# First attention: the value products of a unit in two halves, in two slots

### What is the reference?

```python
def _L0_cond_ref(x, mask, Wq, Wk, Wv, b):
    def proj(W):
        y = jnp.einsum('oc,bct->bto', W, x)
        return y.reshape(B, T, H, Dh).transpose(0, 2, 1, 3)
    Q, K, V = (proj(Wq), proj(Wk), proj(Wv))
    att = jnp.einsum('bhqd,bhkd->bhqk', Q, K) * (1.0 / math.sqrt(Dh))
    att = att + b[0]
    m = mask[:, None, None, :]
    att = att * m + (1.0 - m) * NEG_INF
    att = jax.nn.softmax(att, axis=-1)
    y = jnp.einsum('bhqk,bhkd->bhqd', att, V)
    y = y.transpose(0, 2, 1, 3).reshape(B, T, C)
    return y.transpose(0, 2, 1)
...
x = x + _L0_cond_ref(x, cond_2048, L0_cond_Wq, L0_cond_Wk, L0_cond_Wv, L0_cond_b)
```

### What was edited?

The function that issues the value products takes the half of the keys, `kc`, and issues that half alone (four calls, 8 matmuls in the profile) instead of both. It is called in slot 2 for the first half (behind the transposes), and in slot 3 for the second (behind that slot's score products). Its waits are met at the first of the two calls; the signal to ScalarE comes at the end of the second.

```diff
-                def l0_outputs_t(u):
+                def l0_outputs_t(u, kc):
                     pe.wait_ge(probs0_t_ready, 4 * u + 4)
                     pe.wait_ge(v_copied, max(unit_batch(u) + 1, dense_before(u + 2, "v")))
                     pe.wait_ge(kq_copied, dense_before(u + 2, "kq"))
                     at_least(pe, y0_t_ready, u)
-                    for kc in range(KC):
-                        for j in range(4):
-                            i = mm(bank[6][32 * j:32 * j + 32, 0:N], v_batch[:, unit_batch(u) % 2, kc, 4 * unit_group(u) + j], probs0_t[:, (4 * u + j) % 8, kc], start=(kc == 0), stop=(kc == KC - 1), skip_group_check=True)
-                    i.then_inc(outputs0_t_ready, 1)
+                    for j in range(4):
+                        i = mm(bank[6][32 * j:32 * j + 32, 0:N], v_batch[:, unit_batch(u) % 2, kc, 4 * unit_group(u) + j], probs0_t[:, (4 * u + j) % 8, kc], start=(kc == 0), stop=(kc == KC - 1), skip_group_check=True)
+                    if kc == KC - 1:
+                        i.then_inc(outputs0_t_ready, 1)
...
                     if j == 2 and is_unit(u - 2):
                         l0_outputs(u - 2)
-                    if j == 3 and is_unit(u - 1):
-                        l0_outputs_t(u - 1)
+                    if j >= 2 and is_unit(u - 1):
+                        l0_outputs_t(u - 1, j - 2)
```

### What does the profiler show before the change?

The page is one execution under the profiler, slowest core; times in us unless marked ns, Lnnn a source line. Parts: engine busy times, 40 slices in busy tenths (PEclk is TensorE's granted clock), DMA queues, the critical chain, the costliest instruction groups (busy, mean ns, idle before and its releaser), DMA issues.

```text
span 1448.6 us, 62729 instructions
## 1 busy us (share of the span) xinstructions
PE 1080.0 (75%) x21233; PEld 817.5 (56%) x21233; DVE 1035.1 (71%) x5276; ACT 833.2 (58%) x4382; POOL 625.3 (43%) x1998
## 2 busy tenths in 40 slices
PE   3888888898967776767677676767676767777777
PEld 1343444444466666666666666656666646566665
DVE  1677767763278887888888888878888346666664
ACT  1577667764156665656566565656566046655564
POOL 2355545541045554545455454545455133333331
PEclk9999879969955555555555555555555568887776
DMA  7000000000000000000000000000000000000000
GB/s 286 8 1 2 2 1 2 2 2 1 0 3 0 1 1 1 1 1 1 1 1 1 1 1 1 1 1 1 1 1 1 1 5 8 7 7 7 7 7 11
DMA packets 10921, 14.00 MB, mean 10 GB/s; under 512 B 6036, under 2 KB 8728, under 8 KB 10648
## 3 DMA queue, kind: packets, MB, share of 16 engines
q1 hardware_dynamic: 10792, 12.67, 2.5%
HBM read 10.57 MB, written 2.10 MB: 9 GB/s over the span
## 4 chain that ended last, share of the span: by engine, by line
DVE 32%; PE 25%; issue 20%; ACT 15%; POOL 7%; DMA 1%; SPq 1%; DVEq 1%; POOLq 0%; ACTq 0%
DVE stage_base L1108 7%; DVE bank L1108 6%; DVE cubic L1108 6%; POOL qk_rstd L1015 6%; PE bank L454 6%; PE bank L433 4%; ACT bank L767 3%; DVE linear L1108 3%; ACT q_squared L773 3%; PE bank L518 3%; ACT tanh_hi L766 3%; PE bank L616 2%; DVE gate_sum L1118 2%; PE bank L680 2%; ACT h_split L755 1%
## 5 line engine op out<-in xcount | busy, mean ns | idle before, releaser
L537 PE MATMUL bank<-tanh_hi,coupling_parts 128*128 128x16 f16 x6144 | 249.8, 176 | 181.5 <-ACT tanh_hi L766 180.7
L537 PEld LDWEIGHTS bank<-tanh_hi,coupling_parts 128*128 128x128 bf16 x6144 | 203.3, 105 | 226.6 <-ACT tanh_hi L766 204.3
L1055 DVE TENSOR_REDUCE negmax<-bank 128x2 f32<-128x512 f32 x256 | 171.3, 689 | 95.6 <-PE bank L433 95.3
L766 ACT ACTIVATE tanh_hi<-bank 128x32 f16<-128x32 f32 x512 | 100.9, 197 | 220.7 <-DVE bank L1108 220.7
L708 ACT ACTIVATE probs_t<-bank 128x512 f32<-128x512 f32 x256 | 152.8, 601 | 100.1 <-PE bank L438 98.4
L537 PE MATMUL bank<-tanh_lo,coupling_parts 128*128 128x16 f16 x4096 | 185.6, 174 | 23.9 <-DVE tanh_lo L1147 23.7
L989 POOL TENSOR_TENSOR p_sum<-p_sum,p_term 128x32 f32<-128x32 f32 x384 | 107.6, 280 | 135.6 <-ACT p_term L781 135.6
L537 PEld LDWEIGHTS bank<-tanh_lo,coupling_parts 128*128 128x128 bf16 x4096 | 148.9, 104 | 26.1 <-DVE tanh_lo L1147 25.1
L1015 POOL TENSOR_TENSOR qk_rstd<-qk_mean,minus_half 128x32 f32<-128x32 f32 x16 | 86.8, 5427 | 95.5 <-DVE qk_mean L1248 95.5
L1147 DVE TENSOR_TENSOR tanh_lo<-bank,tanh_hi 128x32 f16<-128x32 f32 x512 | 97.8, 191 | 22.0 <-ACT bank L767 21.5
L1108 DVE SCALAR_TENSOR_TENSOR bank<-bank,stage_base 128x32 f32<-128x32 f32 x512 | 101.7, 199 | 7.6 <-issue 2.0
(11 more groups left out here) (163 smaller groups left out, 2967.2 us busy)
## 6 DMA issues: line engine op xcount, KB each, us to landing
mask_rows<-in_cond_rows_dram SPq DMA_DIRECT2D x4, 512.0 KB, 7.9
SEQ<-in_x_seq_dram SPq DMA_DIRECT2D x1, 2048.0 KB, 15.2
out_dram<-out_sb SPq DMA_DIRECT2D x16, 128.0 KB, 1.7
GI<-in_x_cbn_dram SPq DMA_DIRECT2D x3, 512.0 KB, 8.0
w_hh_sb<-in_w_hh_dram SPq DMA_DIRECT2D x1, 768.0 KB
w_ih_sb<-in_w_ih_dram SPq DMA_DIRECT2D x1, 768.0 KB
w_qkv_sb<-in_w_qkv_dram SPq DMA_DIRECT2D x1, 768.0 KB
GI<-in_x_cbn_dram SPq DMA_DIRECT2D x2, 256.0 KB, 4.3
```

The source lines that it names most:

```text
L537: mm = nc.tensor.matmul(bank[s%2][:, m*16:m*16+16], coupling_parts[:, w, k, m*128:m*128+128], src[:, s%2, k*16:k*16+16], start = (first an ...
L766: activation(tanh_hi[:, s%2], q_psum(s), ACT.Tanh).then_inc(tanh_hi_ready, 1)
L1055: nc.vector.tensor_reduce(negmax0[:, u % 2, :, j], bank[i % 3][:].rearrange("p (c k) -> p c k", c=KC), AXIS_X, ALU.max, negate=True).then_ ...
```

### How long did it take before?

| what | before |
| --- | --- |
| time, median of 3 runs | 1450.29 us (1443.02 to 1465.01) |
| the profiled execution's own time | 1450.49 us, span 1448.6 us |
| busy: TensorE, VectorE, ScalarE, GpSimd | 75%, 71%, 58%, 43% of the span |
| value products (L454), 100 to 290 us | 640 matmuls, 49.4 us busy, mean 431 ns |
| waits of the value products, 100 to 290 us | 9.0 us in 18 waits put down to L697; 4.2 us in 9 put down to L708 |
| score products (L433, L438), 100 to 290 us | 322 + 322 matmuls, 60.1 + 62.2 us busy, mean 291 ns each |

### What did the forecast say?

TensorE together with its waits was taken to set a unit of the first attention; 1450 us plus 14 us for exposed scores, other effects counted 0, gave 1464 us, 1452 to 1476 for 8 in 10.

### What happened to the run time?

New time over old: 1.083, so slower.

The changed kernel takes 1570.49 us (1567.27 to 1572.88, 4 runs) against 1453.74 us for the kernel before (1443.02 to 1465.01, 4 runs, taken with it): ratio 1.083, 95% interval 1.076 to 1.090. It is slower by 117 us, eight times what was forecast.

What follows compares the result with a forecast made beforehand.

Steps and rivals of the forecast that it cites:

- the first half of the value products starts where the whole block started: First attention, projection units: the first half, about 0.53 us, still waits for the copy; slot 3's scores follow in the open.
- this costs 0.33 us in each of 43 units: First attention, units 1 to 63 with a projection: exposed scores, 0.21 + 0.10 plus small change; 43 x 0.33 = 14 us.
- ScalarE and VectorE have gaps enough: First attention: both get slot 3's scores later but have gaps there, so neither gain nor further loss.
- the later stages are untouched: After the first attention: no change in time expected.
- the clock could only help: First attention: a looser rhythm might keep TensorE's clock up, giving back some 18 us over 250 us, for 1446 us.

### Why was the prediction wrong?

The main cause is TensorE's clock. The change puts the wait for the copy of a projection where TensorE has nothing else to do; with that gap in three units of four the clock stays at its lower level (0.50, 1.2 GHz) through nearly all of the first attention, and the kernel takes 1570 us instead of 1454 us. With two transposes issued a second time in the gap (same values, same place), and the rest of the change as it is, the clock came back (at the full level from 203 us to the end of the stage) and the kernel took 1467.89 us. With the same two transposes put behind the gap it took 1606.75 us.

- **That the first half of the value products starts where the whole block started, behind the copy of the projection, with slot 3's score products in the open behind it: right.** The trace after shows copy, 0.57 us of idle time, 8 matmuls, scores, 8 matmuls.
- **That this costs 0.33 us in each of 43 units: the right mechanism, sized too small.** I took the scores' 0.21 + 0.10 us and small change alone. At the full clock (in the kernel with the wait filled) the way from the value products to the next unit's transposes grew from 3.37 to 3.83 us, by 0.46 us: 43 x 0.46 = 20 us in place of 14, which would still have been inside the range. At the low clock it is more: from one key or query unit's value products to the next's are 7.16 us in the changed kernel (207.69 to 214.85) and 6.43 us in the kernel before in its slow stretch (183.03 to 189.46), 0.7 us apart.
- **That ScalarE and VectorE have gaps enough: right.** They are 51% busy from 100 to 200 us, down from 68 to 70%.
- **That the later stages are untouched: right.** From the GRU's first step on the two traces lie 117 to 120 us apart throughout.
- **That the clock could only help: the step that failed.** The sum had no term for a loss of the clock; I counted it at nothing without a reason. I read 0.85 and 0.96 as a clock that a looser rhythm might keep up, worth 18 us (8% of 250 us are 20, and the second half of that stretch was at 0.96 already). I didn't look at how the kernel before gets the clock back after it falls. Its own slow stretch shows it: from 180 to 190 us TensorE is busy for 9.94 of 10 us, since slot 3's scores, slower at that clock, cover the whole wait, and by 200 us it is at full speed again. The change opened that wait at the low clock, 0.57 us of it: TensorE is busy 91% from 100 to 200 us, and in 412 us of the stage the clock came back twice, for less than two units each. That, with the exposed work, is what cost 117 us.
- **The cut in two halves, which the prediction didn't price: it isn't what holds the clock down.** With both halves together in slot 2 the kernel took 1557.39 us at a granted clock of 0.52, and with the halves apart but the copies a slot earlier 1476.49 us, at the full clock from 126 to 240 us.

The sizes, as an estimate from the traces: four units at the low clock take 27.6 us in the changed kernel (from the value products at 207.69 to those at 235.27), four at the full clock took 17.7 us in the kernel before (200.80 to 218.49). In the kernel with the wait filled they take 19.5 us at the full clock (240.16 to 259.66). So at most 1.8 of the 9.9 us per four units is the exposed work at full speed (three times 0.46 is 1.4 of it; the rest holds the doubled transposes of the unit without a wait), and 8.1 us is the clock; over the 63 units that is up to 28 us against 127 us, from which comes off what the kernel before lost to the clock itself (low for some 70 us between its first and its last unit) and what the last units, without projections, don't pay. The measured sum is 118 us.

The Trainium skill, in the page "TensorE: Matmul & The Clock Gate", section "What's actually happening", says that "the default state is throttled, and activity releases the throttle". The traces agree in direction: stretches at 97% busy got the higher clock and held it for 34 us and more, and stretches at 90 to 92% got it for two or three units at most. One at 94% did not get it back before the stage ended.

By what rule the clock falls and returns stays open. Busy shares side by side are a correlation; the pair of kernels with the same transposes in two places shows that the place of the work decides, not by what rule. Nor do the runs tell apart whether the open wait keeps the low clock from returning or, once it is back, makes it fall again: the changed kernel shows some of both.

### What carries over to other kernels?

Where the granted clock is below 1 in places, look at how the kernel gets it back, and price a move of work at both clocks. A stage that heals itself, as this one seems to do (it gets dense when the clock is low, and the clock returns), can be lost if a move opens a gap that the slow clock doesn't fill. Work that stands between a producer's copy and the consumer that waits for it may be holding something up: move it only once the copy itself has been moved earlier. With the copies a slot earlier the same order took 17.3 us for four units at the full clock against 17.7 before the change, though the whole kernel, at 1476.49 us, still wasn't faster, as its clock was low for longer.

### What did the runs show of the hardware that I had not expected?

- More work, less time: the change with 128 transposes more took 1467.89 us, 103 us less than the change without them.
- Gaps of about 0.57 us, once in a unit of about 7 us in three units of four, went with the lower clock for some 400 us, but for two returns of a few us.
- The kernel before loses the clock at times without any change, and its time varies: run beside the kernels with the block whole, the copies earlier and the wait filled, its executions spread from 1435.72 us at a mean granted clock of 0.670 to 1519.26 us at 0.604.
- The record of the granted clock can't be trusted at the start of an execution. In the kernel with the transposes repeated behind the wait it reads 1.00 from 100 to 200 us, while the score products take 406 ns each, as at the low clock; in the kernel before, from 200 to 230 us, at the full clock, they take 272 ns (the third row below):

```profile
100.00:200.00 100.00, 92.42 (x588) 35.12 (x586) 47.39 (x97) 45.97 (x100) 34.64 (x88) 1.00 0.00 1
```
```profile
L438 PE MATMUL bank<-q_max_rows,k_rows 32*128 32x256 f16 x108 | 30.9, 406 | 0.0
```
```profile
L438 PE MATMUL bank<-q_max_rows,k_rows 32*128 32x256 f16 x54 | 9.6, 272 | 0.0
```

The Trainium skill, in the page "TensorE: Matmul & The Clock Gate", section "Seeing it yourself", warns that the records of clock events in a trace have been seen to be unreliable. This row agrees; the duration of a matmul of known shape is the safer clock.
